# Graph attention on eight cores: batches of five blocks in place of four, the last of each in plain fp32

### What does this kernel compute?

```python
# x: 8192 x 256 fp32, adj: 8192 x 8192 int32 (0 or 1)
h = x @ W.T
src = h @ a1
dst = h @ a2
e = jax.nn.leaky_relu(src[:, None] + dst[None, :], negative_slope=0.2)
e = jnp.where(adj == 0, jnp.float32(-9e15), e)
h_prime = jax.nn.softmax(e, axis=1) @ h
return _layernorm(x + h_prime, axis=-1)
```

### What was edited?

Blocks 4 to 63 go in batches of five, four split and one whole, so that blocks 0, 2, 3, 8, 13, ..., 63 are whole. x is loaded in tens of blocks after the first nine. The rings of `x_hi` and `x_lo` stay at eight places and are used as two halves of four. The x work of a batch is spread over ten blocks: in the steady part the product ten blocks ahead of the batch, the dots nine, eight and six, the scaling four and `x_hi` two.

```diff
-X_ENDS = [2, 4, 8] + list(range(16, BLOCKS + 1, 8))
-X_AFTER = {0: 1, 1: 2, 3: 3, **{8 + 4 * n: 4 + n for n in range(len(X_ENDS) - 4)}}
-LAST_LOADS = 44
-QUAD = 4
-BATCH_ENDS = [2] + list(range(QUAD, BLOCKS + 1, QUAD))
+X_ENDS = [2, 4, 9, *range(19, BLOCKS, 10), BLOCKS]
+X_AFTER = {0: 1, 1: 2, 3: 3, 8: 4, 16: 5, 26: 6, 36: 7, 46: 8}
+LAST_LOADS = 48
+MOST = 5
+BATCH_ENDS = [2, 4, *range(4 + MOST, BLOCKS + 1, MOST)]
...
-WHOLE = (0, 2, *range(3, BLOCKS, 4))
+WHOLE = (0, 2, 3, *range(3 + MOST, BLOCKS, MOST))
...
-FIRST_STEADY = 4
+FIRST_STEADY = 7
...
-X_DST_AT = {2: 2, 3: 3, **{first_block(m) - 8: m for m in STEADY}}
-DOTS_AT = {0: [(1, range(2))], 1: [(2, range(2))], 2: [(2, range(2, 4))], 4: [(3, range(4))]}
-for _m in STEADY:
-    DOTS_AT.setdefault(first_block(_m) - 7, []).append((_m, range(2)))
-    DOTS_AT.setdefault(first_block(_m) - 5, []).append((_m, range(2, 4)))
-SCALE_AT = {3: 2, 5: 3, **{first_block(m) - 4: m for m in STEADY}}
-X_HI_AT = {3: 2, 6: 3, **{first_block(m) - 2: m for m in STEADY}}
+X_DST_AT = {2: 2, 4: 3, 7: 4, 11: 5, 15: 6}
+DOTS_AT = {0: [(1, range(2))], 1: [(2, range(2))], 2: [(2, range(2, 5))], 5: [(3, range(3))], 6: [(3, range(3, 5))],
+           8: [(4, range(3))], 9: [(4, range(3, 5))], 12: [(5, range(2))], 13: [(5, range(2, 5))],
+           16: [(6, range(2))], 18: [(6, range(2, 5))]}
+SCALE_AT = {3: 2, 7: 3, 11: 4, 15: 5, 20: 6}
+X_HI_AT = {3: 2, 7: 3, 12: 4, 17: 5, 22: 6}
+for _m in range(FIRST_STEADY, BATCHES):
+    X_DST_AT[first_block(_m) - 10] = _m
+    DOTS_AT.setdefault(first_block(_m) - 9, []).append((_m, range(2)))
+    DOTS_AT.setdefault(first_block(_m) - 8, []).append((_m, range(2, 3)))
+    DOTS_AT.setdefault(first_block(_m) - 6, []).append((_m, range(3, 5)))
+    SCALE_AT[first_block(_m) - 4] = _m
+    X_HI_AT[first_block(_m) - 2] = _m
...
-X_RING = 2 * QUAD
+X_HALF = MOST - 1
+X_RING = 2 * X_HALF
...
-        x_work = sb("x_work", [P, X_SLOTS, QUAD, F])
+        x_work = sb("x_work", [P, X_SLOTS, MOST, F])
...
-            at = parts_of(m)[0] % X_RING
+            at = m % 2 * X_HALF
```

More of the change, by code:

```diff
@@ L52 @@
 ADJ_SLOTS = 8
-X_ENDS = [2, 4, 8] + list(range(16, BLOCKS + 1, 8))
-X_AFTER = {0: 1, 1: 2, 3: 3, **{8 + 4 * n: 4 + n for n in range(len(X_ENDS) - 4)}}
-LAST_LOADS = 44
-QUAD = 4
-BATCH_ENDS = [2] + list(range(QUAD, BLOCKS + 1, QUAD))
+X_ENDS = [2, 4, 9, *range(19, BLOCKS, 10), BLOCKS]
[3 more added lines that the diff above has]
+BATCH_ENDS = [2, 4, *range(4 + MOST, BLOCKS + 1, MOST)]
 BATCHES = len(BATCH_ENDS)
-WHOLE = (0, 2, *range(3, BLOCKS, 4))
+WHOLE = (0, 2, 3, *range(3 + MOST, BLOCKS, MOST))
 PARTS = tuple(b for b in range(BLOCKS) if b not in WHOLE)
 WHOLE_SLOTS = 3
-FIRST_STEADY = 4
+FIRST_STEADY = 7
+assert BATCH_ENDS[-1] == BLOCKS and X_ENDS[-1] == BLOCKS
 def first_block(m):
     return BATCH_ENDS[m - 1] if m else 0
-STEADY = range(FIRST_STEADY, BATCHES)
 SUMS_AT = {0: (), 1: (), 2: (0, 1), BLOCKS - 1: (BLOCKS - 2, BLOCKS - 1), **{b: (b - 1,) for b in range(3, BLOCKS - 1)}}
-X_DST_AT = {2: 2, 3: 3, **{first_block(m) - 8: m for m in STEADY}}
-DOTS_AT = {0: [(1, range(2))], 1: [(2, range(2))], 2: [(2, range(2, 4))], 4: [(3, range(4))]}
-for _m in STEADY:
-    DOTS_AT.setdefault(first_block(_m) - 7, []).append((_m, range(2)))
-    DOTS_AT.setdefault(first_block(_m) - 5, []).append((_m, range(2, 4)))
-SCALE_AT = {3: 2, 5: 3, **{first_block(m) - 4: m for m in STEADY}}
-X_HI_AT = {3: 2, 6: 3, **{first_block(m) - 2: m for m in STEADY}}
+X_DST_AT = {2: 2, 4: 3, 7: 4, 11: 5, 15: 6}
[11 more added lines that the diff above has]
+    X_HI_AT[first_block(_m) - 2] = _m
 WARM_UPS = 3
 RING = 4
-X_RING = 2 * QUAD
+X_HALF = MOST - 1
+X_RING = 2 * X_HALF
 X_SLOTS = 2
@@ L96 @@
 assert NO_SUM < Q_LEAST * math.exp(-SLOPE * SAFE)
-assert TAIL < RING and TAIL < X_RING
+assert TAIL < RING and TAIL < X_HALF
 def gat_kernel(nc, x, adj, x_rows, x_rows_t, W_a, W_t, out):
@@ L277, in wait_x_place @@
         def wait_x_place(eng, r, m):
-            if made_before(r, parts_of(m)[-1], X_RING) > 0:
-                eng.wait_ge(block_done, made_before(r, parts_of(m)[-1], X_RING))
+            with_parts = [n for n in range(BATCHES) if parts_of(n) and n % 2 == m % 2]
+            n = r * len(with_parts) + with_parts.index(m) - 1
+            if n >= 0:
+                eng.wait_ge(block_done, n // len(with_parts) * BLOCKS + parts_of(with_parts[n % len(with_parts)])[-1] + 1)
         def wait_work_used(eng, r, m):
@@ L291, in x_dst_product @@
             eng.wait_ge(x_loaded[sum(end <= batch(m)[0] for end in X_ENDS)], 16)
+            assert batch(m)[-1] < X_ENDS[sum(end <= batch(m)[0] for end in X_ENDS)]
             if m >= X_SLOTS:
@@ L738, in pe_pass @@
         def pe_pass(b, h, x_part, w_part, final=False):
+            m = batch_of(b)
+            at = m % 2 * X_HALF + parts_of(m).index(b)
             for f in range(FK):
-                last = nc.tensor.matmul(acc[:, h, f, :], x_part[:, b % X_RING, f * P:(f + 1) * P],
+                last = nc.tensor.matmul(acc[:, h, f, :], x_part[:, at, f * P:(f + 1) * P],
                                         w_part[:, b % RING, h * BANK:(h + 1) * BANK],
```

### What did one profiled run look like?

One profiled execution on the slowest core, in us unless ns is written; L12 is line 12 of the kernel. 1 busy time (PEld: TensorE's weight loads), 2 busy tenths in 40 slices (PEclk: granted clock), 3 DMA queues, 4 the chain that ended last, 5 costly groups with the idle time before them and its releaser, 6 DMA issues.

```text
span 224.8 us, 2637 instructions; the slowest of 8 cores (223.4 to 224.8 us)
## 1 busy us (share of the span) xinstructions
PE 208.9 (93%) x772; PEld 144.4 (64%) x772; DVE 185.9 (83%) x196; ACT 128.5 (57%) x304; POOL 140.6 (63%) x69
## 2 busy tenths in 40 slices
PE   8498979999999999999999999999999999999950
PEld 6144346476767676777767676858585858587740
DVE  0238999798989898989898989898989999790581
ACT  2332869575766666666666666666666672341360
POOL 0034157787878787868787787878696989900200
PEclk9979999999999999999999999999999999999985
DMA  6999999999989899485746996846575700000023
GB/s 163 178 325 331 346 335 352 312 347 335 313 290 300 275 271 279 157 202 176 203 170 187 264 311 208 208 150 206 160 212 148 225 17 0 3 0 0 0 93 102
DMA packets 13891, 45.83 MB, mean 204 GB/s; under 512 B 1328, under 2 KB 3888, under 8 KB 12976
## 3 DMA queue, kind: packets, MB, share of 16 engines
q1 hardware_dynamic: 13872, 45.62, 66.7%
HBM read 44.57 MB, written 1.05 MB: 203 GB/s over the span
## 4 chain that ended last, share of the span: by engine, by line
PE 77%; DMA 7%; SPq 4%; DVE 4%; POOL 3%; issue 2%; ACT 1%; POOLq 0%; DVEq 0%
PE acc L741 52%; PE acc L755 23%; DMA adj_sb<-adj 7%; POOL w_lo L405 3%; SPq L346 2%; SPq L342 2%; DVE res L641 1%; PE sum_ps L789 1%; PE row_ps L789 1%; PE sum_ps L805 1%; DVE bn L669 1%; DVE sum_ps L596 1%; ACT res L529 0%; DVE x_work L294 0%; SPq L359 0%
## 5 line engine op out<-in xcount | busy, mean ns | idle before, releaser
L405 POOL TENSOR_TENSOR w_lo<-w,w_hi 128x1024 fp32r<-128x1024 f32 x46 | 109.8, 2397 | 37.9 <-ACT w_hi L486 26.9
L562 DVE SCALAR_TENSOR_TENSOR w<-row_ps,node_q,adj_sb 128x1024 f32<-128x1024 f32 x63 | 80.5, 1278 | 2.4 <-PE acc L755 1.5
L486 ACT CAST w_hi<-w 128x1024 fp32r<-128x1024 f32 x46 | 48.3, 1051 | 59.7 <-DVE w L562 59.7
L596 DVE SCALAR_TENSOR_TENSOR sum_ps<-w,node_v,sum_ps 128x1024 f32<-128x1024 f32 x63 | 80.6, 1280 | 0.2
L755 PE MATMUL acc<-w,x_whole 128*128 128x512 f32 x144 | 65.1, 593 | 0.3 <-ACT x_whole L464 0.3
L741 PE MATMUL acc<-w_hi,x_hi 128*128 128x512 f32 x184 | 55.3, 422 | 1.3 <-ACT w_hi L486 1.3
L741 PE MATMUL acc<-w_lo,x_hi 128*128 128x512 f32 x184 | 49.8, 392 | 1.4 <-POOL w_lo L405 1.4
L741 PE MATMUL acc<-w_hi,x_lo 128*128 128x512 f32 x184 | 49.2, 389 | 0.0
L755 PEld LDWEIGHTS acc<-w,x_whole 128*128 128x128 f32 x144 | 27.1, 190 | 28.7 <-issue 25.4
L741 PEld LDWEIGHTS acc<-w_hi,x_hi 128*128 128x128 f32 x184 | 34.3, 188 | 15.9 <-issue 10.0
L741 PEld LDWEIGHTS acc<-w_lo,x_hi 128*128 128x128 f32 x184 | 34.2, 188 | 10.3 <-POOL w_lo L405 3.4
(11 more groups left out here) (55 smaller groups left out, 68.3 us busy)
## 6 DMA issues: line engine op xcount, KB each, us to landing
adj_sb<-adj SPq DMA_DIRECT2D x64, 512.0 KB, 6.2
x_sb<-x SPq DMA_DIRECT2D x7, 1024.0 KB, 13.7
rows_t<-x_rows_t SPq DMA_DIRECT2D x2, 512.0 KB, 7.0
res<-x_rows SPq DMA_DIRECT2D x1, 1024.0 KB, 12.2
out<-res SPq DMA_DIRECT2D x4, 256.0 KB, 2.2
x_sb<-x SPq DMA_DIRECT2D x2, 256.0 KB, 8.8
x_sb<-x SPq DMA_DIRECT2D x1, 512.0 KB, 11.6
w_a<-W_a SPq DMA_DIRECT2D x1, 258.0 KB, 2.7
```

The source lines that it names most:

```text
L405: nc.gpsimd.tensor_tensor(w_lo[:, b % RING, :], w[:, b % RING, :], w_hi[:, b % RING, :].bitcast(F32), ALU.subtract).then_inc(lo_ready, 1)
L486: nc.scalar.copy(w_hi[:, b % RING, :], w[:, b % RING, :]).then_inc(hi_ready, 1)
L562: nc.vector.scalar_tensor_tensor(w[:, b % RING, :], row_ps[:, :], node_q[:, b:b + 1], adj_block(b).bitcast(U32), ALU.max, ALU.min).then_in ...
L596: made = nc.vector.scalar_tensor_tensor(sum_ps[:, :], w[:, b % RING, :], v, sum_ps[:, :], ALU.mult, ALU.add)
```

### What were the times without the change?

| what | before |
|---|---|
| median of 3 runs | 227.37 us (226.76 to 227.41) |
| the profiled execution | 226.62 us, span 224.8 us on its slowest core |
| PE busy | 208.9 us, 93% |
| DVE busy | 185.9 us, 83% |
| ACT busy | 128.5 us, 57% |
| POOL busy | 140.6 us, 63% |
| share of the chain that ended last: PE acc L741 (split blocks) | 52% |
| share of that chain: PE acc L755 (whole blocks) | 23% |
| a dot on ACT (L442), mean | 407 ns, and 187 ns to read the accumulator |
| x product on DVE (L294), mean, four blocks mostly | 1240 ns |

### What happened to the run time?

Run time went up by 6.2%.

The changed kernel takes 240.81 us (median of 4 runs, 240.42 to 241.38) against 227.14 us before: a ratio of 1.0617, interval 1.0597 to 1.0637. The forecast was 236.5 us, between 230 and 239.5: slower, as said, but by 13.7 us and not by the 9.1 us that 236.5 lies above the 227.37 us known then. One of the five executions of the run with two dots one block later showed a lower granted clock on cores 0 to 3 (0.966 to 0.987) and took 239.45 us; it is left out of that run's time, and the run's rows are of core 6.

What follows compares the result with a forecast made beforehand. The prediction took a loop beside TensorE to outgrow TensorE's need: 13.5 us lost, less about 2 us of GpSimd's lead and 2.1 us saved, nothing for the start. It predicted 236.5 us, between 230 and 239.5.

Steps and rivals of the forecast that it cites:

- the loop: Beside TensorE, from one x_lo to the next: grows from 11.50 to about 16.25 us, 13.5 us lost over seven rounds.
- TensorE's saving: On TensorE, 15 whole blocks instead of 18, each costing 0.71 us more than a split one: 2.1 us saved.
- the hold-up: At a batch's second block, ScalarE's w_hi, five scalings and two dots make the next w_lo start about 1.6 us later.
- a lead that GpSimd might have gathered: Before the seven rounds from block 17 to 52, GpSimd may have gathered about 2 us, taken off the loss.
- the start: At the kernel's start, larger x loads and a later x product pull against each other: nothing added.
- The other side: If the scalings fit where ScalarE idles and the lead holds, TensorE stays the limit: 225.3 us; faster given 9%.

### Why was the prediction right in direction and wrong in size?

**The main cause.** The changed kernel is 13.7 us slower mainly because a loop over four engines became longer than TensorE's work on a batch of blocks. VectorE may make the next x product only when GpSimd has made `x_lo`, the low part of the scaled x, and so freed a slot of the buffer `x_work`; after it come the weights `w` on VectorE, their high part `w_hi` on ScalarE, and their low part `w_lo` and the next `x_lo` on GpSimd. With batches of five, and with the scaling of x at a batch's second block, ScalarE puts five scalings and two dots (sums of the x product) between two `w_hi` of this loop. It then takes 16.0 us a batch where TensorE wants 14.3: over seven batches 11.8 us. With the scaling alone moved one block earlier the batches fell to 14.7 us and the kernel to 233.5 us; with a third slot of `x_work`, which opens the loop, they took 14.33 us and the kernel 230.7 us; and the kernel before, with four-block batches, went from 227.4 to 236.9 us when its scaling alone was moved to the second block. So of the 1.7 us a batch above TensorE's need, 1.3 come from the place of the scaling, and the rest from a loop that is longer with five blocks.

**Right: TensorE's saving.** The forecast took 2.1 us off for three whole blocks that become split ones, 0.71 us each. With the third slot of `x_work`, where TensorE did not wait from block 23 on, it took 114.6 us from block 23 to block 63, and the kernel before took 116.1 us: 1.5 us less for two whole blocks fewer. The saving was there and was overrun.

**Right in kind, near in size by luck: the loop.** The forecast put the loop at 16.25 us a batch: 14.7 us, and about 1.6 us by which the scalings and dots hold up GpSimd. The 14.7 us were measured with the scaling moved one block earlier, and the whole loop took 16.0 us, so the hold-up is 1.3 us (GpSimd idle for 1.35 us in the trace). Over seven rounds that is 11.8 us lost in place of 13.5. But 2 us had been taken off for a lead that GpSimd might have gathered by block 17, and there was next to none: the first of the seven rounds already lost 1.7 us. These two misses cancel, and 11.5 us stood in the sum for the 11.8 measured. The forecast relied on ScalarE working strictly in order, and the trace shows it: the `w` that the third block's `w_hi` reads was made by 131.5 us, and the cast began only behind the scalings and dots, at 132.93. The Trainium skill, "PSUM — Partial Sum Buffer", section "Engine vs sequencer instructions", says that the queue of ScalarE is strictly first in, first out. The trace agrees, with this order free of idle time at 130.11 to 132.93 us.

**Wrong: the start.** The step that failed is the sentence that nothing was added for the start, as larger x loads and a later x product would pull against each other. From block 3 to block 18 the batches lost 6.2 us to waits where the kernel before lost 3.5 us in all after its block 3: 2.7 us that the sum lacks. Then 11.8 (the loop) + 2.7 (the start) - 2.1 (TensorE's saving) = 12.4 us, against 12.3 us by which TensorE's time from block 3 to the last block grew in the profiles (189.95 - 177.62). The forecast's own terms (13.5 - 2 - 2.1) add up to 9.4 us, 236.8 us from 227.37, where 236.5 us was written.

The first of the larger x loads had no part in it: with that load of ten blocks cut in two the kernel took 240.7 us. The later product had, but not by being late. It was moved from block 3, where GpSimd is idle, to block 4, where it meets a running `x_lo`, and it took 3.48 us in place of 1.49. With this product alone put back to block 3 it took 1.48 us, TensorE came from block 3 to block 8 2.0 us sooner, and the kernel took 239.0 us, 1.7 us less than the run with the cut load beside it. So 2.0 of the 2.7 us are shown to be this product's. The three next products, at blocks 7, 11 and 15, meet running `w_lo` and take 2.61, 2.61 and 2.57 us, 1.1 us too long each, more than the 0.7 us that are left. That they make up these 0.7 us is not shown; no run took them away.

What is left of the 13.7 us, about 1.3 us, stays open. Block 3 itself began 0.7 us later in the profile of the slowest core, but it began at 24.60 to 26.34 us on the eight cores of the kernel before and at 25.22 to 27.02 us on those of the changed one, so one pair of cores shows no cost here. And the time of the changed kernel is 2.4 to 3.5 us above the span of its slowest core, that of the kernel before 1.75 to 1.9 us: some 0.9 us lie outside the spans, and no run shows why.

**The other side.** The forecast's way to a faster kernel, 225.3 us if the scalings fitted where ScalarE idles and the lead held, did not come about. But the run with a third slot of `x_work` shows what of it is true: from block 23 on TensorE was the limit again, at 14.33 us a batch. It came to block 23 3.4 us later than the kernel before and had made up 1.5 us of that by block 63, and its 230.7 us stayed 3.3 us above the kernel before, of which some 0.9 us again lie outside the spans.

### What carries over to other kernels?

When TensorE shows no gap, look for loops that run beside it over buffers with few slots, and add up one turn of each: before the change this one took 11.5 us against TensorE's 11.6, so there was 0.1 us of room. What an engine that works in order does between two of its instructions on such a loop can matter more than how much it does in all: five scalings, about 2.1 us of ScalarE's work, moved by one block were worth 7 us of the kernel, with ScalarE busy 55% of the span. A change of tile size changes every fixed distance in a schedule ("four blocks ahead" is a batch's first block with fours and its second with fives), so check where each piece lands.

### What did the runs show of the hardware?

In these runs a VectorE product of two SBUF tiles does not share time with a GpSimd instruction that reads SBUF: it waits for its end, and the profile counts the wait as the product's busy time. In the kernel after, the product that starts at 39.73 us lasted 2.61 us, to 42.34; GpSimd's `w_lo` had run until 40.99, 1.35 us before. At 29.17, 51.80 and 63.87 us the same sum holds: the product ended 1.34, 1.35 and 1.35 us after the GpSimd instruction that was running, and alone it took 1.49 us. The timeline after:

```profile
36.20 4.79 POOL L415 TENSOR_TENSOR w_lo<-w,w_hi 128x1024 fp32r<-128x1024 f32 x2 [1.05 <-ACT w_hi L496]
...
39.73 2.61 DVE L304 TENSOR_TENSOR x_work<-x_sb,dst_vec 128x1280 f32<-128x1280 f32 x1
```

It works the other way round as well. In the timeline of the run with three slots, an `x_lo` that began just after a product took 3.66 us in place of 2.4:

```profile
129.90 1.58 DVE L304 TENSOR_TENSOR x_work<-x_sb,dst_vec 128x1280 f32<-128x1280 f32 x1
...
130.09 3.66 POOL L311 TENSOR_TENSOR x_lo<-x_work,x_hi 128x1024 fp32r<-128x1024 f32 x1
```

VectorE's other instructions here, which read one tile from SBUF and one from PSUM, kept their 1.28 us with GpSimd running. The Trainium skill, "SBUF — State Buffer", section "Who interferes with whom", says that a VectorE instruction with two SBUF inputs contends with a GpSimd instruction that reads SBUF, that the ports they share are an exclusive lock, and that the order of issue decides who blocks. These rows agree in both directions.

In the steady part of the changed kernel its own code makes GpSimd wait for the x product before the next `w_lo`, so the product finds GpSimd idle and takes 1.49 us. This wait, 1.73 us a batch, was not on the loop's path: in the batch from 122.73 us on, the `w_lo` behind it ended at 129.26 us, and the next `w_lo` had to wait for its `w_hi` and began at 130.28 us. Nor did the held instructions cost anything where TensorE was the limit: with the third slot of `x_work`, TensorE kept its 14.33 us a batch though `x_lo` was held.
